# One transfer for a chunk's edges, 13 and 10 hand-loaded rows a chunk, and transposes placed between a selection's products

**Trace summary.** The page is one execution under the profiler, slowest core; times in us unless marked ns, Lnnn a source line. Parts: engine busy times, 40 slices in busy tenths (PEclk is TensorE's granted clock), DMA queues, the critical chain, the costliest instruction groups (busy, mean ns, idle before and its releaser), DMA issues.

```text
span 1607.2 us, 43251 instructions
## 1 busy us (share of the span) xinstructions
PE 1481.6 (92%) x11345; PEld 1421.9 (88%) x11345; DVE 1329.9 (83%) x2117; ACT 262.4 (16%) x473; POOL 1129.6 (70%) x1204
## 2 busy tenths in 40 slices
PE   5999999998998989898989989898998989899987
PEld 5899999998898989898989989797998989898986
DVE  6799999997887879797888878687986987798875
ACT  4221111111111111111111111111111111111112
POOL 6777777777777777777767767676776676767722
PEclk9999999999999999999999999999999999999999
DMA  8333333333333333333333333333333333333321
GB/s 193 84 74 79 72 81 74 78 76 79 74 76 78 76 76 75 76 77 77 70 78 68 83 71 76 73 68 77 68 86 67 70 79 68 78 72 78 76 48 42
DMA packets 176401, 123.43 MB, mean 77 GB/s; under 512 B 107131, under 2 KB 156210, under 8 KB 176152
## 3 DMA queue, kind: packets, MB, share of 16 engines
q0 software_dynamic: 37856, 38.82, 14.1%
q1 hardware_dynamic: 105766, 56.86, 13.7%
q10 hardware_dynamic: 32530, 24.94, 6.4%
HBM read 117.10 MB, written 3.40 MB: 75 GB/s over the span
## 4 chain that ended last, share of the span: by engine, by line
SPq 56%; PE 20%; issue 18%; POOL 2%; DMA 2%; DVE 1%; ACTq 1%; ACT 0%; DVEq 0%; POOLq 0%
SPq L401 38%; PE p_pick L1045 13%; SPq L397 9%; SPq L362 4%; SPq L361 3%; POOL gathered L434 2%; PE p_messages L1026 2%; PE p_edges_T L1008 2%; PE p_messages L1053 2%; DMA edges<-in_edge_attr_dram 1%; ACTq L584 0%; PE p_bc L1060 0%; DMA src_first<-in_src_dram 0%; DVE total L891 0%; DVE Y L888 0%
## 5 line engine op out<-in xcount | busy, mean ns | idle before, releaser
L434 POOL DMA_INDIRECT gathered<-Y_rows,src_all x1140 | 1076.0, 944 | 402.1 <-issue 326.2
L1045 PE MATMUL p_pick<-Y_parts,onehot_src 128*128 128x384 f32 (+1 forms) x5520 | 1052.1, 349 | 0.0
L1045 PEld LDWEIGHTS p_pick<-Y_parts,onehot_src 128*128 128x128 f32 x5520 | 986.3, 193 | 10.8
L815 DVE TENSOR_TENSOR onehot_src<-src_spread,p_dve 128x1024 fp32r<-128x1024 int32 x345 | 405.8, 1214 | 0.0
L775 DVE TENSOR_TENSOR masked<-p_pick,layer_mask 128x448 f32<-128x448 f32 x345 | 213.7, 621 | 206.2 <-PE p_pick L1045 205.4
L784 DVE TENSOR_REDUCE gathered<-masked 128x64 f32<-128x448 f32 x345 | 309.1, 933 | 0.0
L553 ACT COPY edges_T<-p_edges_T 128x512 f32<-128x512 f32 x196 | 114.8, 586 | 1109.7 <-PE p_edges_T L1008 812.4
L1008 PE MATMUL p_edges_T<-ident,edges 128*128 128x128 f32 x782 | 133.3, 295 | 96.3 <-DMA edges<-in_edge_attr_dram 93.0
L1026 PE MATMUL p_messages<-w_edges,edges_T 128*128 128x128 f32 x1564 | 208.1, 276 | 2.1 <-ACT edges_T L553 2.1
L1026 PEld LDWEIGHTS p_messages<-w_edges,edges_T 128*128 128x128 f32 x1564 | 203.0, 192 | 3.5 <-issue 2.6
L1008 PEld LDWEIGHTS p_edges_T<-ident,edges 128*128 128x128 f32 x782 | 84.9, 144 | 114.8 <-DMA edges<-in_edge_attr_dram 100.1
(11 more groups left out here) (128 smaller groups left out, 201.9 us busy)
## 6 DMA issues: line engine op xcount, KB each, us to landing
row_tile<-Y_rows SPq DMA_DIRECT2D x2560, 0.2 KB
edges<-in_edge_attr_dram SPq DMA_DIRECT2D x190, 192.0 KB
slow_tile<-Y_rows ACTq DMA_DIRECT2D x1920, 0.2 KB
src_spread<-codes ACTq DMA_DIRECT2D x155, 128.0 KB
gathered<-Y_rows,src_all POOLq DMA_INDIRECT x1140
edges<-in_edge_attr_dram SPq DMA_DIRECT2D x191, 64.0 KB
src_spread<-codes ACTq DMA_DIRECT2D x35, 64.0 KB
Y_rows<-Y SPq DMA_DIRECT2D x6, 256.0 KB
```

Of the source, the lines that this page charges most:

```text
L434: nc.gpsimd.indirect_dma_start(out=gathered[c % G][0:parts, j * D:(j + 1) * D], out_offset=None, in_=table, in_offset=bass.IndirectOffsetO ...
L815: nc.vector.tensor_tensor(onehot_src[k % SRC_SLOTS][:, :, :], sources.unsqueeze(1).to_broadcast([P, CLASSES, P]), p_class_node.unsqueeze(2 ...
L1045: last = nc.tensor.matmul(p_pick[k % 2][:, 0:blocks * D], onehot_src[k % SRC_SLOTS][:, r, :], Y_parts[:, part, r:NW:CLASSES, :], start=(r ...
```

**Old kernel.**

| what | value |
|---|---|
| median of 3 runs | 1611.86 us (1610.83 to 1612.99) |
| profiled execution: its own time / span of the trace | 1610.21 us / 1607.2 us |
| TensorE busy | 1481.6 us (92%) |
| TensorE idle before the transposes of edges, while edges were on their way | 96.3 us |
| VectorE busy | 1329.9 us (83%) |
| VectorE masks (345, 621 ns each), sums of layers (345, 933 ns each) | 213.7 us, 309.1 us |
| VectorE busy in one chunk with two picks (154.12 to 161.91 us) | 7.5 of 7.8 us |
| GpSimd busy | 1129.6 us (70%) |
| SyncE's issues of rows (L401), share of the chain that ended last | 38% |
| first and last gather of Y's rows | 56.38 us, 1535.92 us |
| first of GpSimd's additions in the final normalization | 1586.65 us |

**Reference program.**

```python
features = x[src]                                   # gather, 200000 x 64
M_in = concatenate([features, edge_attr_64], axis=1)
Y = relu(M_in @ M_W.T + M_b)                        # a message for each edge
Z = segment_sum(Y, dst, num_segments=6250)
U_in = concatenate([x, Z], axis=1)
out = layernorm(x + relu(U_in @ U_W.T + U_b), axis=-1)
```

**Change tried.**

- The edges of a chunk are assigned to partitions as (p j) for all eight tiles (before: six tiles so, and the last two one after the other), so that one 256 KB transfer loads them instead of one of 192 KB and one of 64 KB. Sources, codes, layers and indices are read in the same order, the two small tables of sources with a stride of 8 elements.
- SyncE loads 13 rows a chunk for every 10th chunk (18 chunks, from chunk 20) instead of 16 for every 9th (20 chunks); ScalarE 10 rows a chunk for every 14th (13 chunks) instead of 12 for every 12th (15 chunks). Two tiles are picked in 159 chunks and one in 31: 349 picks. GpSimd has 1140 gathers of Y's rows as before.
- In a chunk with picks, the four transposes of its edges stand after the first four pairs of products of its first pick instead of ahead of the pick.
- The masked layers are written with the layer innermost, so that VectorE's sum reads them side by side; the mask reads PSUM with the stride instead.

```diff
-    RT = 6
-    RUN = RT * P
     G = 6
...
     SPREADS = 4
-    CODED = TILES - RT
+    CODED = 2
+    UNCODED = TILES - CODED
     ROWS_TILE = TILES - 2
-    ROWS_EVERY = 9
-    ROWS_AT_ONCE = 16
-    row_chunks = list(range(2 * ROWS_EVERY + 1, NC, ROWS_EVERY))
+    ROWS_EVERY = 10
+    ROWS_AT_ONCE = 13
+    row_chunks = list(range(2 * ROWS_EVERY, NC, ROWS_EVERY))
     row_steps = {row_chunks[t] - s: (t, P - s * ROWS_AT_ONCE - ROWS_AT_ONCE)
...
-    SLOW_EVERY = 12
-    SLOW_AT_ONCE = 12
+    SLOW_EVERY = 14
+    SLOW_AT_ONCE = 10
     SLOW_STEPS = -(-P // SLOW_AT_ONCE)
-    slow_chunks = list(range(2 * SLOW_EVERY + 2, NC, SLOW_EVERY))
+    slow_chunks = list(range(2 * SLOW_EVERY - 5, NC, SLOW_EVERY))
     slow_steps = {slow_chunks[t] - 2 - SLOW_STEPS + s: (t, s * SLOW_AT_ONCE, min(P, (s + 1) * SLOW_AT_ONCE))
...
     def loaded_by(c):
-        return sum(16 if d < X else 32 for d in range(c % EDGE_SLOTS, c + 1, EDGE_SLOTS))
-
-    edge_whole = edge_attr[0:X * CHUNK, :].rearrange("(c p j) d -> c p (j d)", p=P, j=TILES)
-    edge_rows = edge_attr[0:NC * CHUNK, :].rearrange("(c e) d -> c e d", e=CHUNK)
-    edge_runs = edge_rows[:, 0:RUN, :].rearrange("c (p j) d -> c p (j d)", p=P)
-    edge_ones = edge_rows[:, RUN:CHUNK, :].rearrange("c (t e) d -> c e t d", e=P)
+        return sum(16 if d < NC else 32 for d in range(c % EDGE_SLOTS, c + 1, EDGE_SLOTS))
+
+    edge_runs = edge_attr[0:NC * CHUNK, :].rearrange("(c p j) d -> c p (j d)", p=P, j=TILES)
...
         layer_mask = [sb(f"layer_mask{u}", [P, CODED, LAYERS]) for u in range(2)]
-        masked = [sb(f"masked{u}", [P, LAYERS, D]) for u in range(2)]
+        masked = [sb(f"masked{u}", [P, D, LAYERS]) for u in range(2)]
         stage = sb("stage", [P, 6 * CHUNK])
...
                     sp.wait_ge(s_edges_T, c - EDGE_SLOTS + 1)
-                if c < X:
-                    sp.dma_start(edges[u][:, :], edge_whole[c]).then_inc(s_edges_loaded[u], 16)
-                elif c < NC:
-                    sp.dma_start(edges[u][:, 0:RT * D], edge_runs[c]).then_inc(s_edges_loaded[u], 16)
-                    sp.dma_start(edges[u][:, RT * D:TILES * D].rearrange("p (t d) -> p t d", d=D),
-                                 edge_ones[c]).then_inc(s_edges_loaded[u], 16)
+                if c < NC:
+                    sp.dma_start(edges[u][:, :], edge_runs[c]).then_inc(s_edges_loaded[u], 16)
                 else:
...
             sp.dma_start(slow_sources[:, :],
-                         chunk_rows(src)[slow_chunks[0]:NC:SLOW_EVERY, ROWS_TILE * P:(ROWS_TILE + 1) * P]
-                         ).then_inc(s_slow_sources_loaded, 16)
+                         chunk_rows(src)[slow_chunks[0]:NC:SLOW_EVERY, ROWS_TILE:CHUNK:TILES],
+                         allow_slow_non_contiguous=True).then_inc(s_slow_sources_loaded, 16)
             sp.dma_start(row_sources[:, :],
-                         chunk_rows(src)[row_chunks[0]:NC:ROWS_EVERY, ROWS_TILE * P:(ROWS_TILE + 1) * P]
-                         ).then_inc(s_row_sources_loaded, 16)
+                         chunk_rows(src)[row_chunks[0]:NC:ROWS_EVERY, ROWS_TILE:CHUNK:TILES],
+                         allow_slow_non_contiguous=True).then_inc(s_row_sources_loaded, 16)
...
                 nc.vector.tensor_tensor(masked[k % 2][:, :, :],
-                                        p_pick[k % 2][:, 0:LAYERS * D].rearrange("p (b d) -> p b d", d=D),
-                                        layer_mask[c % 2][:, t, :].unsqueeze(2).to_broadcast([P, LAYERS, D]),
+                                        p_pick[k % 2][:, 0:LAYERS * D].rearrange("p (b d) -> p d b", d=D),
+                                        layer_mask[c % 2][:, t, :].unsqueeze(1).to_broadcast([P, D, LAYERS]),
                                         ALU.mult).then_inc(s_masked, 1)
...
                 nc.vector.tensor_reduce(gathered[c % G][:, j * D:(j + 1) * D],
-                                        masked[k % 2][:, :, :].rearrange("p b d -> p d b"), AX.X, ALU.add
+                                        masked[k % 2][:, :, :], AX.X, ALU.add
                                         ).then_inc(s_pick_summed, 1)
...
+            def transpose_pair(c, q):
+                u = c % EDGE_SLOTS
+                if q == 0:
+                    pe.wait_ge(s_edges_loaded[u], loaded_by(c))
+                turned = nc.tensor.transpose(p_edges_T[:, q * P:(q + 1) * P], edges[u][:, q * P:(q + 1) * P],
+                                             ident[:, :])
+                if q == (PAIRS if c < NC else TQ) - 1:
+                    turned.then_inc(s_edges_T, 1)
+
             def transpose_edges(c):
-                u = c % EDGE_SLOTS
-                pe.wait_ge(s_edges_loaded[u], loaded_by(c))
                 for q in range(PAIRS if c < NC else TQ):
-                    last = nc.tensor.transpose(p_edges_T[:, q * P:(q + 1) * P], edges[u][:, q * P:(q + 1) * P],
-                                               ident[:, :])
-                last.then_inc(s_edges_T, 1)
+                    transpose_pair(c, q)
...
-            def pick(k):
+            def pick(k, turn=None):
                 if k == 0:
...
                                                 stop=(r == CLASSES - 1 and part == 1))
+                    if turn is not None and r < PAIRS:
+                        transpose_pair(turn, r)
                 last.then_inc(s_picked, 1)
...
                         windows(c - 1)
-                    if c < NC:
+                    if c < NC and not picks_of[c + 1]:
                         transpose_edges(c + 1)
...
                     for k in picks_of[c + 1]:
-                        pick(k)
+                        pick(k, c + 1 if k == picks_of[c + 1][0] else None)
```

More of the change, by code:

```diff
@@ L495, in spread_src @@
             def spread_src(c):
-                q, k0 = c - X, (picked_tiles(c)[0] - RT) * P
+                q, k0 = c - X, (picked_tiles(c)[0] - UNCODED) * P
                 if q >= SPREADS:
@@ L680, in _ @@
                 dve.wait_ge(s_src_rows_loaded[h0], 16 * (1 + (n % 16 > 0)))
-                nc.vector.tensor_scalar(src_codes[h0][0:n, :], src_rows[h0][0:n, RUN:CHUNK], CLASS_NODES - 1, None,
-                                        ALU.bitwise_and).then_inc(s_codes, 1)
+                nc.vector.tensor_scalar(src_codes[h0][0:n, :].rearrange("c (j p) -> c j p", j=CODED),
+                                        src_rows[h0][0:n, :].rearrange("c (p j) -> c j p", j=TILES)[:, UNCODED:TILES, :],
+                                        CLASS_NODES - 1, None, ALU.bitwise_and).then_inc(s_codes, 1)
             copy_odd_index(1, src_all)
@@ L743, in _ @@
             dve.wait_ge(s_index_even, 2)
-            link(nc.vector.tensor_scalar(src_layer[:, :, :], src_all[:, :, RT:TILES], CLASS_NODES.bit_length() - 1,
+            link(nc.vector.tensor_scalar(src_layer[:, :, :], src_all[:, :, UNCODED:TILES], CLASS_NODES.bit_length() - 1,
                                          None, ALU.logical_shift_right))
@@ L813, in compare_src @@
                     dve.wait_ge(s_picked, k - SRC_SLOTS + 1)
-                sources = src_spread[q % SPREADS][:, (j - RT) * P:(j - RT + 1) * P]
+                sources = src_spread[q % SPREADS][:, (j - UNCODED) * P:(j - UNCODED + 1) * P]
                 nc.vector.tensor_tensor(onehot_src[k % SRC_SLOTS][:, :, :],
@@ L938, in turn_index @@
                 for j in range(t, t + PAIRS):
-                    ends = floats[h0][0:n, j:RUN:RT] if j < RT else floats[h0][0:n, j * P:(j + 1) * P]
-                    last = nc.tensor.transpose(p_index[batch % 2][:, (j - t) * n:(j - t + 1) * n], ends,
-                                               ident[0:n, 0:n])
+                    last = nc.tensor.transpose(p_index[batch % 2][:, (j - t) * n:(j - t + 1) * n],
+                                               floats[h0][0:n, j:CHUNK:TILES], ident[0:n, 0:n])
                 last.then_inc(s_index_T, 1)
```

**Effect.** New time over old: 1.0156, so slower.

The changed kernel takes 1637.48 us (median of 4 runs, 1635.92 to 1638.08) against 1612.4 us before: the ratio is 1.0156, with a 95% interval of 1.0138 to 1.0173. It is 25 us slower where it was forecast 86 us faster.

The account below looks back on a forecast made before the run. SyncE's queue was taken to bound the kernel; relieved, GpSimd's gathers would bind, ending near 1480 us, plus 40 behind them for a span of 1520, and with 3 us between time and span and some friction 1526 us, range 1502 to 1562.

Parts of the forecast that it names:

- SyncE's queue set the pace before, at 8.0 us a chunk: Kernel before, 400 to 1500 us: nine SyncE chunks take 71.9 us, 8.0 each, while TensorE needs 7.26 on average and waits.
- its chunk would fall from 8.87 to 7.2 us: SyncE's queue: three rows (1.25 us) and one issue of edges (0.4) fewer a chunk, so it no longer binds.
- GpSimd's 1140 gathers, 7.49 us a chunk, are the next limit: GpSimd: gathers of 0.944 us with 0.305 between, 1424 us in all from 56.4 on, ending near 1480 instead of 1537.
- 40 us behind it: After the last gather: chunks of the ring and the update, 70 us before, about 40 with GpSimd just ahead of TensorE.
- the few us added for friction: Whole kernel: allowance for three engines at nearly one pace, with 3 us between time and span, taking 1520 to 1526 us.
- TensorE's placement of transposes costs what the block did: TensorE: transposes interleaved with products were expected to cost about what the block of four costs in the kernel before.
- mask and sum of the layers together cost no more: VectorE: the mask and the sum of the layers were expected to take together no more than before.
- the way to about 1670 us: VectorE: strided PSUM mask twice as long without a faster sum, 1.2 us more a chunk; slower overall had chance 0.03.
- VectorE's load before: VectorE in a chunk with two picks: taken as busy 7.5 of 7.8 us, leaving little room for a longer mask.
- 3% for slower: Whole kernel: chance 0.03 that the change makes it slower, against 0.95 for faster and 0.02 for same.

**Why the prediction was wrong.**

**The cause.** The change made the kernel 1.56% slower (1637.48 against 1612.4 us) because cutting SyncE's rows from 16 to 13 a chunk moved the places at which it loads row numbers into registers. With 16 a step every register load started at a multiple of 16 elements and took 1.18 us; with 13 a step seven in ten start off a multiple of 4 elements and take 2.87 us. SyncE's queue, whose order also holds the loads of edges, bound the kernel before and bound it harder after. With the register loads begun at the multiple of 4 below, a few values left unused and all else as changed, the kernel took 1516.2 us, 121 us less.

**That SyncE's queue set the pace before, at 8.0 us a chunk:** right. From the first register load to the last, 178 chunks later, it took 1445.6 us, 8.12 a chunk. With 2.31 us added to each of its 160 register loads, by moving the table one element, the kernel before took 1979 us (one run): 368 us more, where 160 x 2.31 = 370.

**That its chunk would fall from 8.87 to 7.2 us:** this is the step that failed. The prediction took three rows (1.25 us) and one issue of edges (0.4 us) away and carried the register load, which it did not name as a term, over at its old price. Both removals came; in the changed kernel they are offset by 1.7 us more for a slow load. A chunk with a slow load took 8.8 us, and ten chunks in a row took 82.6 us (from the register load at 164.3 us to the one at 246.9). That is 8.26 each. It is more than before, although a chunk with a slow load takes about what each chunk with rows took then, because every 9th chunk had been without rows and the new schedule has rows in all ten. Over the whole run, the first and the last register load stand 179 chunks and 1480.4 us apart, 8.27 a chunk against 8.12 before; 0.15 us for 179 chunks is 27 us, about the 25 us lost. Had all ten loads stayed near 1.2 us, the same ten chunks would take 12 us less, 7.1 each, close to the 7.2 forecast.

**That GpSimd's 1140 gathers, 7.49 us a chunk, are the next limit, with their end near 1480 us and 40 us behind it:** not seen in the changed kernel, as SyncE never let go, but right once it did. With aligned register loads the last gather started at 1482.7 us and 31.5 us followed, in a span of 1514.2. The time of 1516 us lies in the range given (1502 to 1562), but it is that of another kernel than the one forecast. It lies 10 us under the central 1526 because the tail, put at 40 us, was shorter and the few us added for friction were not needed: TensorE was busy 97% of the span.

**That TensorE's placement of transposes costs what the block did:** right within what can be measured. A chunk with two picks went from 7.79 to 7.86 us, and setting the block back changed the time from 1637.48 to 1635.02 us in the changed kernel and from 1516.2 to 1515.86 us in the one with aligned loads.

**That mask and sum of the layers together cost no more:** right, and better. The mask, which reads PSUM with a stride, stayed at 622 ns; the sum, which now reads its seven values side by side, fell from 933 to 608. So the way to about 1670 us that the prediction named, a mask twice as long on a VectorE without room, did not come. VectorE's load before, in a chunk with two picks, was also put too high, at 7.5 of 7.8 us, by adding instructions that overlap in part; counted once, it is 7.2.

**The chances.** 3% for slower was too little. Every chunk of before that was read for SyncE's queue held a register load of 16 values from a multiple of 16, and the diff changed both the number and the start. A term whose shape the change alters has no measured price yet; the prediction treated it as one that had.

**What to carry to other kernels.**

Where addresses of DMAs are read from SBUF into registers, choose the number per step, or round the start down, so that each load begins at a multiple of four 4-byte elements. Let it also end at one: with the start aligned, 16 values took 1.19 us and 15 took 1.59, so the fourth, unused value of a group makes the load shorter. When a change splits work differently, list each instruction whose start, size or stride moves, and price it anew even if its line in the diff did not change: here a 25 us loss and a 96 us gain lay one index apart. A queue that only issues has no busy time; read its share of the chain, line by line.

**What the runs showed of the hardware.**

The price of a register load depends on its start. On SyncE 16 values took 1.18 us from a multiple of 4 elements and 3.49 us from one element further; 13 values 1.17 and 2.87 us. On ScalarE 10 values took 1.16 and 2.36 us. Off the multiple this is about 0.22 us a value (3.49/16, 2.87/13), on it about 0.07 (1.18/16). An even start that is no multiple of 4 was slow too.

The aligned loads also show what is counted. Their medians are 0.72 us for 8 values and 0.96 for 12 (ScalarE, kernel before), 1.18 for 16 (SyncE, kernel before), but 1.36 for 11 (SyncE, changed kernel), and 1.38 for 14 and 1.59 for 15 (SyncE, register loads aligned).

```profile
L580 ACTq TENSOR_LOAD <-slow_sources x165: 720/962/992, 133.6 to 1554.1; - x165
```

An estimate from these: each whole group of four costs as much as one single value, about 0.2 us, and each load 0.35 us besides. Then 15 values are six pieces (three groups and three values), 1.55 us, and 16 are four, 1.15; off the multiple all 16 are single, 3.55. This is also why 13 aligned values cost as much as 16. It is as though four were fetched at once; how the engine does it was not looked at.

The Trainium skill, in "Runtime: NRT & Kernel Launch", section "Instruction fetch mechanics", puts a register load at about 200 ns a register even in bulk, where it speaks of the loads that the runtime puts in ahead of a kernel. The loads here are the kernel's own and read SBUF. Their slow starts come to nearly the same price (0.22 us a value); for the aligned ones the measured 0.07 us decides.

Strided or not, VectorE read 448 values a partition of PSUM for the mask in the same time (621 and 622 ns). The order in which the sum over seven layers reads SBUF did matter: 933 ns with the seven values 64 elements apart, 608 ns side by side.
